# Chunk 0's tokens enter PSUM by opening transposes, after the adapter's first product; the ids are fetched ahead of x

### What is the reference?

```python
w1, w2 = W1[language_ids], W2[language_ids]
h = relu(einsum('bsh,bha->bsa', x, w1) + b1[language_ids])        # 256 -> 64
adapted = einsum('bsa,bah->bsh', h, w2) + b2[language_ids]        # 64 -> 256
y = x + adapted
x = x + (y - mean(y)) * rsqrt(var(y) + LN_EPS) * gamma + beta
x = x + L1(x)      # gated feed-forward, expert and shared, mixed by a gate
x = x + L2(x)      # 256 x 256 product of the sequence
x = x + L3(x)      # 256 -> 1024 -> 256, part of the output by an expert
```

### What does the change do?

The dummy matmuls that opened the groups give way to 15 dummy matmuls of 128 columns into another bank (30 instructions). `l0_hidden(0)` comes first, then x of all four tiles, as transposes of which the first of a tile opens its group. ScalarE issues the fetch of the ids ahead of that of x. SyncE's program is as it was.

```diff
@@ first_tokens
                     for k in range(KB):
                         mm = pe.matmul(l0_first[n][:, k * P:(k + 1) * P], xs[:, 0, k, n * P:(n + 1) * P], ident[:],
-                                       start=False, stop=False)
+                                       start=(k == 0), stop=False, is_transpose=True)
@@ TensorE's program
             pe.wait_ge(warm_ready, 1)
-            for n in range(NT):
-                pe.matmul(l0_first[n], warm[:], warm[:, 0:1].to_broadcast([P, D]), start=True, stop=False)
+            keep_busy(15)
+            l0_hidden(0)
             pe.wait_ge(ident_ready, 1)
-            pe.wait_ge(x_landed[0], 16)
-            first_tokens(range(TPB))
-            l0_hidden(0)
-            first_tokens(range(TPB, NT))
+            first_tokens(range(NT))
             first_adapted()
             l0_hidden(1)
             keep_busy(2)
@@ ScalarE's program
+            act.dma_start(ids_s[:], ids[:]).then_inc(ids_landed, 16)
             act.dma_start(xs[:, 0], x[0]).then_inc(x_landed[0], 16)
-            act.dma_start(ids_s[:], ids[:]).then_inc(ids_landed, 16)
             act.wait_ge(eps_ready, 1)
```

### Where does the old version spend its time?

One profiled execution on the slowest core, in us unless ns is written; L12 is line 12 of the kernel. 1 busy time (PEld: TensorE's weight loads), 2 busy tenths in 40 slices (PEclk: granted clock), 3 DMA queues, 4 the chain that ended last, 5 costly groups with the idle time before them and its releaser, 6 DMA issues.

```text
span 387.0 us, 4802 instructions
## 1 busy us (share of the span) xinstructions
PE 381.4 (99%) x1712; PEld 312.4 (81%) x1712; DVE 197.8 (51%) x310; ACT 171.2 (44%) x257; POOL 107.7 (28%) x78
## 2 busy tenths in 40 slices
PE   8999999999999999999999999999999999999996
PEld 6687787787888888888888888888888888888884
DVE  2864774365957566475433233585533332345522
ACT  3784745562254333554323432574333243454542
POOL 0575533744980999702000000500200000000000
PEclk9999999999999999999999999999999999999999
DMA  6965223100340222000100000000100000000101
GB/s 217 352 206 191 85 81 91 49 24 26 98 132 30 84 81 56 1 0 17 39 0 2 0 0 2 0 0 3 55 0 2 0 0 2 0 0 2 54 0 54
DMA packets 10455, 19.69 MB, mean 51 GB/s; under 512 B 3650, under 2 KB 4802, under 8 KB 10434
## 3 DMA queue, kind: packets, MB, share of 16 engines
q1 hardware_dynamic: 10288, 18.89, 15.0%
q10 hardware_dynamic: 146, 0.52, 0.4%
HBM read 17.31 MB, written 2.10 MB: 50 GB/s over the span
## 4 chain that ended last, share of the span: by engine, by line
PE 95%; DVE 1%; SPq 1%; DMA 1%; issue 1%; ACT 0%; DVEq 0%
PE ps L384 30%; PE ps L386 30%; PE ps L385 30%; PE ps L452 1%; PE ps L398 1%; DVE z L799 1%; SPq L239 1%; DMA l0c<-l_c 1%; PE ps L438 1%; PE ps L427 0%; PE ps L421 0%; PE ps L486 0%; PE ps L411 0%; PE ps L492 0%; PE ps L487 0%
## 5 line engine op out<-in xcount | busy, mean ns | idle before, releaser
L849 DVE TENSOR_TENSOR hid<-ps,hid 128x512 f32<-128x512 f32 x64 | 44.2, 690 | 92.4 <-PE ps L386 82.3
L713 ACT ACTIVATE hh<-hid 128x512 fp32r<-128x512 f32 x64 | 40.5, 632 | 97.9 <-DVE hid L849 97.9
L857 DVE TENSOR_TENSOR hl<-hid,hh 128x512 fp32r<-128x512 f32 x64 | 55.1, 861 | 35.9 <-ACT hh L713 35.4
L709 ACT ACTIVATE hid<-ps 128x512 f32<-128x512 f32 x64 | 38.1, 596 | 53.0 <-PE ps L386 51.6
L951 DVE TENSOR_TENSOR hl<-hid,hh 128x512 fp32r<-128x512 f32 x32 | 23.3, 727 | 38.8 <-ACT hh L743 38.8
L384 PE MATMUL ps<-x1h,eh 128*128 128x512 f32 x96 | 37.6, 392 | 0.0
L736 ACT ACTIVATE hid<-ps,l3b 128x512 f32<-128x512 f32 x32 | 22.1, 690 | 34.8 <-PE ps L386 33.4
L386 PE MATMUL ps<-x1l,eh 128*128 128x512 f32 x96 | 37.4, 390 | 0.0
L385 PE MATMUL ps<-x1h,el 128*128 128x512 f32 x96 | 37.4, 390 | 0.0
L385 PE MATMUL ps<-x1h,sl 128*128 128x512 f32 x96 | 37.4, 390 | 0.0
L386 PE MATMUL ps<-x1l,sh 128*128 128x512 f32 x96 | 37.4, 390 | 0.0
(11 more groups left out here) (137 smaller groups left out, 762.5 us busy)
## 6 DMA issues: line engine op xcount, KB each, us to landing
raw<-l_e SPq DMA_DIRECT2D x16, 384.0 KB, 3.1
raw<-l_s SPq DMA_DIRECT2D x8, 384.0 KB, 3.0
out<-xs SPq DMA_DIRECT2D x8, 256.0 KB, 2.1
raw<-l_w SPq DMA_DIRECT2D x8, 224.0 KB, 2.4
xs<-x SPq DMA_DIRECT2D x3, 512.0 KB, 5.2
z<-x_tok SPq DMA_DIRECT2D x3, 512.0 KB, 7.1
xs<-x ACTq DMA_DIRECT2D x1, 512.0 KB, 3.3
g0s<-g SPq DMA_DIRECT2D x1, 512.0 KB, 6.3
```

What stands on the lines that cost most here:

```text
L709: act.activation(hid[:, s % 2], up[s % 2][:, 0], ACT.Gelu_apprx_tanh).then_inc(l1_gelu, 1)
L713: act.activation(hh[:, slot(i, s)], hid[:, s % 2], ACT.Copy).then_inc(l1_hi, 1)
L849: dve.tensor_tensor(hid[:, s % 2], up[s % 2][:, 1], hid[:, s % 2], ALU.mult).then_inc(l1_mul, 1)
L857: dve.tensor_tensor(hl[:, slot(i, s)], hid[:, s % 2], hh[:, slot(i, s)].bitcast(F32), ALU.subtract).then_inc(l1_split, 1)
```

### How fast was the old version?

| what | value |
|---|---|
| median of 3 runs | 388.86 us |
| the profiled execution | 389.12 us, span 387.0 us |
| PE (TensorE matmul) busy | 381.4 us, 99% |
| DVE (VectorE) busy | 197.8 us, 51% |
| ACT (ScalarE) busy | 171.2 us, 44% |
| POOL (GpSimd) busy | 107.7 us, 28% |
| granted TensorE clock, mean | 1.0 |

### What happened to the run time?

New time over old: 1.0016, so close to no change.

The changed kernel takes 389.54 us (median of 15 runs, 388.73 to 390.26); the kernel before, timed beside it, 388.98 us (15 runs, 388.80 to 389.33). The ratio is 1.0016, 95% interval 1.0009 to 1.0023: slower by 0.56 us, about a seventh of a per cent. The fastest run is as fast as before; what grew is the spread, 1.5 us for 0.5 us.

The account below looks back on a forecast made before the run. TensorE was taken to bound the kernel (381.4 of 387.0 us); -0.2 us behind the product and +0.25 us for its later start summed to about zero, 388.9 us, between 388.3 and 389.5.

Parts of the forecast that it names:

- What bounds the start: Start of the kernel: the adapter's weights land at 6.0 us and chunk 0's first product starts at 6.14.
- The step that failed: Dummies ahead of the product: speed changes near 4.05 us, they end at 6.2 to 6.6, product about 0.25 us late.
- The moment of 4.05 us: TensorE's change of speed during the dummies, read from weight loads of 338 ns, only the last one 288.
- The quick pace: Dummies of 128 columns after TensorE's change of speed: 0.13 us apart, as late in the adapter.
- The all-slow case: TensorE slow through all 30 dummies, 0.27 us each: end at 9.2 us, 3 us late, 391.9 us; a few per cent.
- The saving: Behind the product: 8 transposes in 0.90 us instead of two tiles of x in 1.09 us, 0.2 us less.
- x later at no cost: Fetch of x behind the ids: x may come some 0.4 us later at no cost, its tiles being off the chain.
- The sum: Whole kernel: -0.2 us from the transposes and +0.25 us from the later product, about zero, 388.9 us.

### Why was the prediction wrong: the dummies outlast the weights, and the more so the later the quick rate comes?

The main cause of the loss is the row of 30 dummy instructions ahead of the adapter's first product, together with a change of TensorE's rate that comes at another moment in each execution. At the slow rate these instructions start 0.213 us apart, at the quick rate 0.112 us. In the profile of the changed kernel the adapter's weights had landed at 5.9 us, but the dummies held the product back until 7.24 us; in the kernel before it waited for the weights and started at 6.14. With the 15 dummy matmuls cut to 11 and all else as in the changed kernel, the mean span fell from 387.81 to 387.24 us; with x's fetch ahead of the ids', the same cut took it from 387.70 to 387.15. The kernel before has 387.2. So the surplus of dummies costs about 0.55 us of the mean span. The device times show it less clearly. With 15 dummy matmuls the median was 389.54 us beside 388.98 of the kernel before, with 11 it was 389.28 and 389.24 beside 389.17; but the ratios to it, 1.0009 and 1.0010, have intervals (1.0000 to 1.0018, 0.9999 to 1.0021) that overlap the 1.0009 to 1.0023 of the changed kernel. Over half of the runs with 11 took 2.1 to 3.2 us beyond their span instead of 1.8; why they did is open.

Point by point:

- **What bounds the start.** The prediction said that the landing of the adapter's weights at 6.0 us sets the start of the product, and that a shift of the start goes through to the end. The second half held to the tenth: in the profiles of before and after, 372.0 us follow the first expert matmul. The first half held only while the dummies are done by then.
- **The step that failed: when the quick rate comes, and so how late the dummies end.** The prediction put the moment at 4.05 us and used it as a property of the kernel; so 16 to 19 of the 30 dummies were to run quickly and to end at 6.2 to 6.6 us, and the product was to start 0.25 us late on average. In the profiled execution of the changed kernel the quick rate came near 6.4 us and the product started 1.10 us late. With only the order of two fetches changed, TensorE's program the same, it came near 4.2 us, the dummies took 5.09 us and not 6.15, and the span was 387.0. The moment is not given by TensorE's instructions. In the eight profiled executions of all kernels it lay near 4.2, 4.4, 4.7, 4.8, three times near 6.4 and once at 9.7 us. Every microsecond it comes later costs about 0.47 us while dummies run (1 - 0.112/0.213); the two executions of the same program show 1.06 us for 2.2.
- **Two readings that were wrong and nearly cancelled.** The moment of 4.05 us came from a weight load of 288 ns, taken for the last of the eight dummies; it was the first, at 1.09 us, and the loads were slow until 4.24 us and quick from 4.67 us on. The quick pace was taken as 0.13 us an instruction; it is 0.112. With 4.7 us and 0.112 the product would have started some 0.25 us late in the profiled execution of the kernel before as well (an estimate: with the rate at 4.2 us it started at 6.18 us, and 4.7 is 0.5 us later at 0.47 us each, so 6.4 for 6.14). So 0.25 us was a fair figure for that one execution by luck, and too small for the others.
- **The all-slow case: likelier and cheaper than said.** It was put at a few per cent and at 3 us, with 0.27 us an instruction. At 0.213 us all 30 end near 7.6 us, 1.5 us late; with the 0.14 us won behind the product and the 387.0 us of the kernel before, that would make a span near 388.4 (an estimate). Four of the 15 spans of the changed kernel are 388.3 to 388.5. None of these was profiled, so that they are such cases is not shown.
- **Why the kernel before hardly felt it.** It had 8 dummy instructions of 256 columns, which end before 4.9 us at either rate, and then useful work, two tiles of x, which ended by 5.7 us at the quick rate. In an execution of the kernel before with only the ids fetched first, where the quick rate came near 6.4 us, they ended at 6.53 us. So a rate that late holds its product back by 0.4 us, where 30 dummies hold it back by 1.1.
- **The saving: right in kind, too large.** Eight transposes behind the product instead of two tiles in eight instructions were to save 0.2 us. They took 1.02 us for 1.09, and from the product to the first expert matmul it is 8.80 us (with 11 dummy matmuls and x first) for 8.87, where both products waited for the weights. The saving is 0.07 us. The estimate took 0.113 us each from four transposes that ran in 0.45 us behind other transposes; eight of them right behind the product took 0.128 us each.
- **x later at no cost.** This missed a second effect. With the ids ahead of x the first id is read in 0.47 us and not 1.24, and the weights go out 0.94 us earlier. But then they are in flight together with x. They landed at 5.9, 6.6, 6.2, 6.0 and 6.5 us in five profiles with that order, at 6.0, 5.9 and 6.0 in three with x ahead: 0.3 us later in the mean. The kernel before with this part alone took 0.3 us more in the mean span (387.54 for 387.23). That the landing is what cost it there is argued and not shown: in its one profile the product waited for the two tiles, run at the slow rate. With 15 and with 11 dummy matmuls the order of the fetches made 0.1 us in the mean span, which is not resolved.
- **The size.** The sum was 388.9 us, no change, and 389.54 was measured, 0.56 us above the kernel before. In the two profiles the terms came out as +1.10 us for the later start and -0.14 from there to the first expert matmul (8.73 for 8.87: 0.07 us of the transposes, and 0.07 because the product took 1.01 us and not 1.08 where it had no landing to wait for), +0.96 in all, for the +0.25 and -0.2 of the prediction.

The Trainium skill says in "TensorE: Matmul & The Clock Gate", section "What's actually happening", that the monitor which lets the array's clock go from 1.2 to 2.4 GHz runs freely and is not reset at a kernel's start, so that the transition falls at another place from run to run. The traces agree: near 4.2 us and near 6.4 us with the same program. It puts the variation at half a microsecond either way; these two lie 2.2 us apart, and here the measurement decides. By that rule a moment read from one trace was one draw of several, and the range had to include the others.

In "DMA: Bandwidth & Descriptors", section "Issuing engines are not separate DMA queues", the Trainium skill says that transfers issued from different engines run on the same DMA engines and interleave. The traces agree: the weights from SyncE's queue took 2.44 to 2.5 us where x from ScalarE's queue had gone first, and 3.3 to 4.0 us beside it.

What stays open: what the order of the fetches costs in the changed kernel, what makes the time beyond the span grow in some runs, and how the moment of the quick rate is spread over more than the eight profiled executions.

### What carries over to other kernels?

Filler work ahead of a wait must end by the landing at the slow rate, not at the rate that one profile happened to show. With x's fetch first, 22 dummy instructions gave spans within 0.5 us of each other and 30 gave 1.6 us. With the ids first, 22 gave 1.2 us, and 16 left a gap after which three of twelve runs lost 2 us. None of these kernels was faster than the kernel before: the mean span with 22 dummies and x first is 387.15 us for 387.2, so that useful work is the better filler is not shown, nor that dummies are. A fetch issued earlier is only worth what its landing shows: ask what else is in flight, and read landings, not issues. And when a minimum, a median and a maximum stand in one row, look up which instruction has the minimum before a moment is read from it.

### What did the runs show of the hardware?

- The granted clock column stood at 1.00 in every stretch from the start, also while weight loads of one shape took 338 ns, which took 190 later, and fp32 instructions of 256 columns came 0.427 us apart, which came 0.216 apart later. The factor of two is that of 1.2 to 2.4 GHz; at the start of this kernel it is read from durations and not from that column. Here is the changed kernel's stretch of 5 to 6 us, inside the slow part (PE, PEld, DVE, ACT and POOL busy with their counts; then the clock, the DMA share and GB/s):

```profile
5.00:6.00 1.00, 1.00 (x7) 1.00 (x7) 0.00 (x0) 0.00 (x0) 0.00 (x0) 1.00 1.01 373
```

- TensorE stayed slow across a pause: after 3.8 us of dummies and 1.87 us of idleness it ran slow through 8 product instructions (1.97 us) and the first of the 8 transposes, until 9.7 us.
- A register load of one id from memory took 0.46 to 0.47 us before x was moving and 1.24 to 1.43 us with 512 KB of x on the way.
- At the quick rate fp32 transposes of 128 x 128 start 0.109 us apart, one instruction each; an fp32 matmul with the identity, of the same size, takes two instructions, 0.112 us apart. Behind the adapter's product four tiles took 1.02 us by transposes, two tiles 1.09 us by matmuls.
